# Feed-forward products among the expert units, one root for both tiles of the state layer, phase sums in PSUM, filling products before the last turns

**Profile.** One profiled execution on the slowest core, in us unless ns is written; L12 is line 12 of the kernel. 1 busy time (PEld: TensorE's weight loads), 2 busy tenths in 40 slices (PEclk: granted clock), 3 DMA queues, 4 the chain that ended last, 5 costly groups with the idle time before them and its releaser, 6 DMA issues.

```text
span 282.7 us, 3647 instructions; the slowest of 8 cores (277.8 to 282.7 us)
## 1 busy us (share of the span) xinstructions
PE 237.4 (84%) x1252; PEld 183.3 (65%) x1252; DVE 200.7 (71%) x609; ACT 114.9 (41%) x204; POOL 75.0 (27%) x78
## 2 busy tenths in 40 slices
PE   3798989999899979999979959983499969957555
PEld 2666767777688868988858836872346854434454
DVE  4689978967247643466654596477979499888994
ACT  2253434666322232332422363753467144681211
POOL 0000000300192398000599300003230002258430
PEclk9999999999999998999999995997759988985957
DMA  6999200000040000000000000000000000000001
GB/s 133 287 316 361 97 0 2 1 1 2 0 167 2 0 0 0 2 1 2 0 0 0 2 1 0 0 3 0 1 0 0 2 1 0 0 0 0 0 2 38
DMA packets 2035, 10.09 MB, mean 36 GB/s; under 512 B 352, under 2 KB 736, under 8 KB 1504
## 3 DMA queue, kind: packets, MB, share of 16 engines
q1 hardware_dynamic: 2016, 9.86, 11.1%
HBM read 9.59 MB, written 0.26 MB: 35 GB/s over the span
## 4 chain that ended last, share of the span: by engine, by line
PE 62%; DVE 23%; ACT 6%; POOL 3%; DMA 3%; issue 2%; SPq 0%; DVEq 0%; POOLq 0%
PE bank L730 9%; PE bank L717 5%; PE bank L719 5%; PE bank L718 5%; PE bank L445 3%; DMA W<-pack_dram 3%; PE bank L1545 2%; PE bank L515 2%; PE bank L509 2%; PE bank L1089 2%; PE bank L472 2%; PE bank L500 2%; POOL SR L1035 1%; DVE STAT L595 1%; PE bank L1132 1%
## 5 line engine op out<-in xcount | busy, mean ns | idle before, releaser
L946 DVE TENSOR_TENSOR SR<-SR,bank 128x512 f32<-128x512 f32 x32 | 22.0, 688 | 38.1 <-ACT SR L860 35.2
L860 ACT ACTIVATE SR<-bank 128x512 f32<-128x512 f32 x32 | 19.1, 597 | 61.2 <-PE bank L719 56.1
L730 PEld LDWEIGHTS bank<-W,SR 128*128 128x128 f32 x256 | 33.3, 195 | 3.1 <-issue 1.2
L730 PE MATMUL bank<-W,SR 128*128 128x128 f32 x256 | 34.0, 278 | 0.0
L717 PE MATMUL bank<-xl,w12h 128*128 128x512 f32 x64 | 28.2, 441 | 1.9 <-POOL w12l L1000 1.9
L1000 POOL TENSOR_TENSOR w12l<-W,w12h 128x1024 fp32r<-128x1024 f32 x4 | 9.4, 2372 | 73.2 <-ACT w12h L543 50.3
L719 PE MATMUL bank<-xh,w12h 128*128 128x512 f32 x64 | 25.8, 404 | 0.0
L718 PE MATMUL bank<-xh,w12l 128*128 128x512 f32 x64 | 25.4, 397 | 0.0
L873 DVE SCALAR_TENSOR_TENSOR TOK<-bank,ROUTE,TOK 128x128 f32<-128x128 f32 x64 | 18.0, 344 | 3.2 <-PE bank L730 3.0
L445 PEld LDWEIGHTS bank<-W,SR 128*128 128x128 f32 x96 | 11.7, 141 | 9.7 <-issue 7.2
L445 PE MATMUL bank<-W,SR 128*128 128x128 f32 x96 | 14.4, 273 | 1.1 <-DVE SR L670 1.1
(11 more groups left out here) (402 smaller groups left out, 590.9 us busy)
## 6 DMA issues: line engine op xcount, KB each, us to landing
W<-pack_dram SPq DMA_DIRECT2D x1, 3072.0 KB, 25.5
W<-pack_dram SPq DMA_DIRECT2D x1, 1546.5 KB, 17.5
TOK<-ints_dram SPq DMA_DIRECT2D x1, 1152.0 KB, 6.4
TOK<-tok_dram SPq DMA_DIRECT2D x1, 1024.0 KB, 11.8
W<-pack_dram SPq DMA_DIRECT2D x1, 581.5 KB, 7.3
TOK<-tok_dram SPq DMA_DIRECT2D x2, 256.0 KB, 5.4
TOK<-tok_dram SPq DMA_DIRECT2D x1, 512.0 KB, 9.3
SIN<-phase_dram SPq DMA_DIRECT2D x1, 512.0 KB, 12.4
```

What stands on the lines that cost most here:

```text
L730: p = pe.matmul(blk(bank[6 + m % 2], i), blk(gt[k % 3], i), w("w3", 256 * (m % E) + 128 * c, 256 * (m % E) + 128 * c + 128), start=(c == 0 ...
L860: act.activation(sil[c], bank[2 + 2 * c][:], ACT.Silu).then_inc(act_done, step(ma, f"sil.{k}"))
L946: dve.tensor_tensor(gt[k % 3], sil[c], bank[3 + 2 * c][:], ALU.mult).then_inc(dve_done, step(md, f"gated.{k}"))
```

**Old kernel.**

- time, median of 2 runs: 283.8 us (283.79 to 283.8)
- the profiled execution: 284.46 us, span 282.7 us on core 2
- busy shares: PE 84%, DVE 71%, ACT 41%, POOL 27%
- chain of waits, by engine: PE 62%, DVE 23%, ACT 6%, POOL 3%
- last expert product down: ends at 164 us of the span
- state layer's first product on mixed values: starts at 205 us
- phase layer's norm: statistics at 226 us
- granted TensorE clock, 255 to 260 us: 0.50

**Task.**

```python
# four layers, each: xn = _layernorm(x); x = x + attn(xn) + ffn(xn)
# layer 0 ffn: 8 experts, h12 = x @ w12; silu(h1) * h2; @ w3; weighted sum
# layer 1 attn: elu features, KV = K^T V, context = Q KV / Z;  layer 1 and 2 ffn:
gate = jnp.einsum('bsd,hd->bsh', x, wg)      # hidden 384: three blocks of 128
up = jnp.einsum('bsd,hd->bsh', x, wu)
h = jax.nn.silu(gate) * up
return jnp.einsum('bsh,dh->bsd', h, wd)
# layer 2 attn ("state"): norm again, 3-tap mix, tanh/sigmoid projections, scan over time
# layer 3 attn ("phase"):
pos_ret = (pos_cos * pos_mem_cos + pos_sin * pos_mem_sin) / sqrtD
kv_ret = (key_cos * kv_mem_cos + key_sin * kv_mem_sin) / (jnp.sqrt(gate_cumsum) * sqrtD)
blended = bw[..., 0:1] * pos_ret + bw[..., 1:2] * kv_ret
ln = (blended - mu) / jnp.sqrt(var + 1e-05) * ln_g + ln_b
return x + ln @ Wo + bo
# layer 3 ffn: gate, up and down products on values rounded to FP4 in blocks of 16
```

**Modification.** The three up-products of the linear layer's first tile move into the expert stage (`up` among the units 29 to 31), their SiLU and gating with them. The linear layer's later up-products stand earlier on TensorE. Both tiles of the state layer's norm share one root, taken after the linear layer's end; the mix of both tiles comes before the feed-forward block, whose first two up-products move behind the projections. In the phase layer the two addends of each sum are multiplied by `IWO` one after the other into the same bank, the position pair before the second half of the gate products; the absolute values move from VectorE to ScalarE. Ten and six filling products (`keep_busy`, their results unused) stand ahead of the two last turns.

```diff
+            def up(c, after):
+                gate, at_ = 2 + 2 * (c % 2), 128 * c
+                pe.wait_ge(dve_done, done(md, after))
+                for to, a in ((bank[gate], at_), (bank[gate + 1], at_ + FH)):
+                    pe.matmul(to[:], FW[:, a:a + 128], xlow[0][:], start=True, stop=False)
+                    m = pe.matmul(to[:], FW[:, a:a + 128], xhigh[0][:], start=False, stop=True)
+                m.then_inc(pe_done, step(mp, f"gu{c}.0"))
...
-                if k >= 2:
+                if k >= 30:
+                    pe.wait_ge(dve_done, done(md, f"fh{k - 30}.0"))
+                elif k >= 2:
                     pe.wait_ge(dve_done, done(md, f"gated.{k - 2}"))
                 product(bank[2 + 2 * c], w12h, w12l, 512 * e + 128 * c, (xh0[t], xl0[t]), True, True)
...
-                if k >= 2:
+                if 2 <= k < 30:
                     down(k - 2)
-            down(sets[-2])
-            down(sets[-1])
+                if k == 29:
+                    up(0, "gated.28")
+                    down(28)
+                    up(1, "gated.29")
+                elif k >= 30:
+                    down(k - 1)
+            up(2, "gated.30")
+            down(31)
...
+                if k == 29:
+                    for c in range(2):
+                        act.wait_ge(pe_done, done(mp, f"gu{c}.0"))
+                        act.activation(fsil[c], bank[2 + 2 * c][:], ACT.Silu, scale=1.0 / 127.0).then_inc(act_done, step(ma, f"fs{c}.0"))
...
+                if k == 29:
+                    for c in range(2):
+                        dve.wait_ge(act_done, done(ma, f"fs{c}.0"))
+                        dve.scalar_tensor_tensor(fh[1][0][c], bank[3 + 2 * c][:], 1.0 / 127.0 ** 2, fsil[c], ALU.mult, ALU.mult)\
+                           .then_inc(dve_done, step(md, f"fh{c}.0"))
...
             pe.wait_ge(dve_done, done(md, "gated.31"))
-            up(0, 0)
-            pe.wait_ge(dve_done, done(ad, "comb.15"))
-            up(1, 0)
+            for c in range(2):
+                ffn_down(pe, ap, ad, 1, 0, c, bank[4], c == 0, False)
             pe.wait_ge(dve_done, done(ad, "xn.1"))
             transposes(pe, ap, "tx.1", lambda i: blk(XNT, 4 + i), bank[1])
             pe.wait_ge(act_done, done(aa, "xn.1"))
+            pe.wait_ge(dve_done, done(ad, "fh2.0"))
             for h in range(2):
                 for i in (2 * h, 2 * h + 1):
                     m = pe.matmul(bank[3 - h][:, 256 * (i % 2):256 * (i % 2) + 256], blk(xn[1], i), WKV, start=True, stop=True)
...
-            up(2, 0)
-            pe.wait_ge(dve_done, done(ad, "kvb.0"))
-            for c in range(2):
-                ffn_down(pe, ap, ad, 1, 0, c, bank[3], c == 0, False)
+            ffn_down(pe, ap, ad, 1, 0, 2, bank[4], False, True)
             up(0, 1)
+            pe.wait_ge(dve_done, done(ad, "xd.0"))
+            up(1, 1)
             pe.wait_ge(dve_done, done(ad, "q2.0"))
             pe.wait_ge(dve_done, done(ad, "kf.0"))
             for n in range(8):
...
-            ffn_down(pe, ap, ad, 1, 0, 2, bank[3], False, True)
+            up(2, 1)
             pe.wait_ge(dve_done, done(ad, "m"))
             pe.wait_ge(dve_done, done(ad, "q2.1"))
             context(0)
-            up(1, 1)
             ffn_down(pe, ap, ad, 1, 1, 0, bank[0], True, False)
-            up(2, 1)
             pe.wait_ge(dve_done, done(ad, "fh1.1"))
             context(1)
...
+            act.wait_ge(pe_done, done(mp, "gu2.0"))
+            act.wait_ge(dve_done, done(md, "fh0.0"))
+            act.activation(fsil[0], bank[2][:], ACT.Silu, scale=1.0 / 127.0).then_inc(act_done, step(aa, "fs2.0"))
             query(0)
             features(0)
-            ffn_scalar(act, ap, aa, ad, 1, 0, 0)
-            ffn_scalar(act, ap, aa, ad, 1, 1, 0)
...
+            dve.wait_ge(act_done, done(aa, "fs2.0"))
+            count(dve.scalar_tensor_tensor(fh[1][0][2], bank[3][:], 1.0 / 127.0 ** 2, fsil[0], ALU.mult, ALU.mult), "fh2.0")
...
+            update(0)
...
-            gated(2, 0)
...
             gated(0, 1)
-            update(0)
+            gated(1, 1)
             context(0)
-            gated(1, 1)
             gated(2, 1)
-            state_norm(dve, ad, 0)
+            dve.wait_ge(dve_done, done(ad, "x.0"))
+            statistics_of(dve, ad, "s0bn", 0)
             update(1)
             context(1)
...
+            dve.wait_ge(dve_done, done(ad, "x.1"))
...
+            b, q, r = RT[:, 7, 0:8], RT[:, 6, 0:16], RY[:, 0:16]
+            count(dve.tensor_tensor(b, RT[:, 4, 0:8], RT[:, 5, 0:8], ALU.add), "sb")
+            dve.wait_ge(dve_done, done(ad, "sb"))
+            count(dve.tensor_scalar(q[:, 0:8], b, 128.0 * EPS, None, ALU.add), "sq1")
+            count(dve.tensor_scalar(q[:, 8:16], b, 1.0 + EPS, 128.0 * EPS * EPS, ALU.mult, ALU.add), "sq")
+            dve.wait_ge(dve_done, done(ad, "sq"))
+            for _ in root_steps(dve, ad, "s", q, r, 16):
                 pass
...
-            turned(0)
-            pe.wait_ge(dve_done, done(bd, "low.0"))
-            up(0, 0)
-            up(1, 0)
             for t in range(2):
                 pe.wait_ge(dve_done, done(bd, f"h.{t}"))
                 transposes(pe, bp, f"th.{t}", lambda i: blk(XHT[t], i), bank[TH[t]])
+            turned(0)
             states(0)
             project(0)
+            turned(1)
             states(1)
-            pe.wait_ge(dve_done, done(bd, "fh0.0"))
-            turned(1)
+            pe.wait_ge(dve_done, done(bd, "low.0"))
+            up(0, 0)
             project(1)
             pe.wait_ge(dve_done, done(bd, "low.1"))
+            up(1, 0)
...
 
             normalised(0)
-            high(0)
-            ffn_scalar(act, bp, ba, bd, 2, 0, 0)
             first_tap(0)
             edges(1)
             first_tap(1)
             edges(0)
-            ffn_scalar(act, bp, ba, bd, 2, 1, 0)
+            high(0)
...
             states(1)
+            ffn_scalar(act, bp, ba, bd, 2, 0, 0)
             gates(1)
-            for c, t in ((2, 0), (0, 1), (1, 1), (2, 1)):
+            for c, t in ((1, 0), (2, 0), (0, 1), (1, 1), (2, 1)):
                 ffn_scalar(act, bp, ba, bd, 2, c, t)
...
 
-            low_half(0)
-            normalise(dve, bd, "h.0", 0, XHT[0], mean_t(0), r2_t(0))
-            state_norm(dve, bd, 1)
-            normalise(dve, bd, "h.1", 1, XHT[1], mean_t(1), r2_t(1))
-            gated(0, 0)
+            dve.wait_ge(pool_done, done(wl, "clip"))
+            for t in range(2):
+                normalise(dve, bd, f"h.{t}", t, XHT[t], mean_t(t), r2_t(t))
             taps(0)
             taps(1)
+            low_half(0)
             scan(0)
-            gated(1, 0)
             low_half(1)
             rest(0)
             scan(1)
+            gated(0, 0)
             rest(1)
+            gated(1, 0)
             gate(0)
             gated(2, 0)
...
+            def part_of(to, terms, name, last):
+
+                pe.wait_ge(dve_done, done(cd, name))
+                for i in range(4):
+                    m = pe.matmul(half_bank(to, i), blk(terms, i), IWO[:], start=(not last and i % 2 == 0), stop=(last and i % 2 == 1))
+                return m
...
             gate_up(1)
+            part_of(PB, rc3, "rc", False)
+            part_of(PB, rs3, "rs", True).then_inc(pe_done, step(cp, "pos"))
             pe.wait_ge(dve_done, done(cd, "fh0"))
             gate_up(2)
             pe.wait_ge(dve_done, done(cd, "fh1"))
...
             pe.wait_ge(act_done, done(ca, "gcol"))
-            pe.wait_ge(dve_done, done(cd, "ksum"))
-            for i in range(4):
-                m = pe.matmul(half_bank(KB, i), blk(ksum3, i), IWO[:], start=True, stop=True)
-                if i % 2:
-                    m.then_inc(pe_done, step(cp, f"ret.{i // 2}"))
-            pe.wait_ge(act_done, done(ca, "xqt"))
-            pe.wait_ge(dve_done, done(cd, "pos"))
-            for i in range(4):
-                m = pe.matmul(half_bank(PB, i), blk(pos3, i), IWO[:], start=True, stop=True)
-            m.then_inc(pe_done, step(cp, "pos"))
+            part_of(KB, tc3, "tc", False)
+            part_of(KB, ts3, "ts", True).then_inc(pe_done, step(cp, "ret"))
             pe.wait_ge(dve_done, done(cd, "fh3"))
+            keep_busy(pe, 10, bank[0])
             pe.wait_ge(pool_done, done(cl, "h_out.0"))
             for c in range(3):
                 turn(c, 0)
             down(0)
+            keep_busy(pe, 6, bank[6])
...
             act.wait_ge(dve_done, done(cd, "nb"))
...
             key(0)
...
             value_gate(1)
...
+                    act.wait_ge(pe_done, done(cp, "pos"))
+                    act.wait_ge(dve_done, done(cd, "w0"))
+                    for j in range(4):
+                        m = act.activation(pw4[:, j, :], half_bank(PB, j), ACT.Copy, scale=w0c[:, j:j + 1])
+                    count(m, "pw")
             for part in range(2):
                 for c in range(3):
...
-            absolute(1)
```

(81 more changed lines are left out.)

**Forecast.** Limits differed by stage: TensorE in the experts, late SiLUs and roots ending the linear layer. Experts and state -2.5, phase layer -0.1, end -0.4 us: 283.8 - 3.0 = 280.8 us, between 277.8 and 283.2.

**Outcome.** The kernel now needs 1.2% less time.

The changed kernel takes 279.7 us (median of 11 executions) against 283.44 us for the kernel before (10 executions): a ratio of 0.9884, 95% interval 0.9852 to 0.9915. It is faster by 1.2%, and within 2%. Each ratio is to executions of the kernel before that were timed beside it.

What follows compares the result with a forecast made beforehand.

Steps and rivals of the forecast that it cites:

- The gate products still start cold after the scans: Phase layer: early position product spares little, VectorE still has rounding before the blend, gate products stay cold; -0.1 us.
- Up-products among the experts, 2.8 us later: Expert stage, TensorE the chain: twelve 128x512 products of 0.23 us each move the units' end back by 2.8 us.
- One root for both tiles, first state product 7.5 us earlier: Linear layer's end: one root from near 190 to near 192.6, first state product at 197.5 instead of 205.0.
- Two more up-blocks in the state layer's stretch, 1.9 to 3 us: TensorE's stretch after 205: eight products at 0.23 to 0.43 us cost 1.9 to 3 us, counted as 2.2.
- Experts and state layer together, -2.5 us: Sum up to the phase layer: 2.8 - 7.5 + 2.2 = -2.5 us.
- Filling products, -0.4 us, with a possible delay of about 1 us: Last turn and product down: filling could halve them (-1.8 us) or delay the turn about 1 us; counted -0.4.
- The way to no gain, 283.9 us: Expert units wait for banks (3.5 us), state stretch stays cold (+3 us), six filling products delay last turn 1.3 us.

**Why the prediction was right, and why its steps were not.**

The prediction was 280.8 us, a gain of 3.0 us; measured were 279.7 us and a ratio of 0.9884 (0.9852 to 0.9915), 3.3 us of 283.8. The time lay in the range, and that was luck. 2.5 of the 3.0 us were booked on the experts and the state layer, whose stages gave 0.3 us up to the phase layer; 0.5 us, its end included, was booked on the phase layer, which became 2.2 us shorter on the median core and 3.7 us on the slowest (47.9 to 44.2 us). The two errors nearly cancelled.

**The main cause.** The gain hangs on where the position products stand in the phase layer. With them put back behind the key products, and all else of the change kept, the kernel took 283.29 us, 1.0039 of the kernel before timed beside it, where the changed kernel has 0.9884. In their new place they fill 3.6 us of a gap in which TensorE had idled for 5.16 us. TensorE has two clocks here, 1.2 and 2.4 GHz: the granted clock from 255 to 260 us was 0.50 before and 1.00 after, and the gate products took about 0.76 us a pair of passes instead of 1.38.

Four cases separate the clock from VectorE's load, by the start of the rounding of the hidden values after the third gate pair, read on one core of each. It was 6.03 us in the kernel before. It was 4.77 us with eight filling products put into the same gap and nothing else changed: a high clock, but VectorE busy without a break. It was 6.03 us again on the slowest core with the position products late, where VectorE had as few operations as in the changed kernel, but the clock was low. It was 3.61 us with both. So less work on VectorE pays only at the high clock. Not all of the loss with the late products is clock: the blend then also waits 3.58 us for them, behind the sums' 32 passes, of which the kernel before had only 16. The two shares were not separated.

The Trainium skill, TensorE: Matmul & The Clock Gate, section "Why this matters for your kernels", advises against long idle gaps between bursts of matmuls; this trace agrees, with a clock of 0.50 behind a gap of 5.16 us and 1.00 behind one of 1.65 us. On four of the eight cores of the kernel before, the clock was also low behind gaps of only 1.78 and 0.69 us.

**"The gate products still start cold after the scans": false.** This was the step that failed. The prediction saw that the position products moved ahead of these products, and didn't ask what they do to the gap. It counted 0.1 us for the phase layer. From its first product to the first turn, the median of the cores fell from 38.2 to 35.3 us, 2.9 us.

**Up-products among the experts, 2.8 us later: nearly right.** The twelve products cost 0.23 us each, as read. On the median core the linear layer's last key product started 3.2 us later.

**One root for both tiles, first state product 7.5 us earlier: right mechanism, too large.** From the key product to the first state product it was 33.7 us before and 27.4 after, 6.3 us less. The linear layer's last SiLU came at 186.35 us on the slowest core, 183 on the old scale, near the 184 expected. The root's statistics began at 192.84 us, about where the prediction had put them with the experts' delay, but the root took 3.8 us (to 196.60) instead of the 2.6 counted, and the eight normalisations behind it 3.13 us, where two times four had taken 2.1 us before.

**Two more up-blocks in the state layer's stretch, 1.9 to 3 us: right in size.** It grew from 26.5 to 29.3 us, 2.8 us, of which 1.1 us is TensorE waiting for VectorE's first gated block; 2.2 us were counted. The upper bound was reckoned too low: eight products of 0.43 us are 3.4 us, not 3.

**Experts and state layer together, -2.5 us: not shown, and too large by the stages.** The three errors add up to -0.3 us at the phase layer's first product. With the changes of the experts, the linear and the state layer alone, the stages behind it were nearly as before, except that none of six cores had the 15.2 to 15.6 us stretch to the first gate pair that four of eight cores showed before. Over whole spans this part is worth 1.35 us (278.95 to 277.6 us, median of the cores with a mean clock of at least 0.91), so the larger share of its gain is probably the steadier clock at the start of the phase layer and not the shorter chain. That is read from traces and was not tried by itself.

**Filling products, -0.4 us, with a possible delay of about 1 us: about nothing.** The last turn and its product down fell from 3.8 to 2.5 us, but the six filling products, 2.78 us in all, held up the last turn: first to last turn took 6.3 us instead of 4.9. Without any filling product the kernel took 278.81 us, 0.9879 of the kernel before, against 0.9884 with them, and the end took 2.5 us on all eight cores all the same. They bought nothing. By the traces they cost 1.3 us, from the phase layer's first product to the end 44.0 us against 42.7; the ratios don't show it.

**The way to no gain, 283.9 us: did not come, one term of it did.** The six filling products did hold up the last turn, by 1.3 to 1.4 us, as it says. Its terms (3.5 and 3 us lost, 7.5 and 0.1 gained, 1.3 lost) give 284.0 us.

**What to carry to other kernels.**

Look for stages where TensorE stands idle while VectorE scans or rounds, and read the granted clock behind the gap: independent products that have to be done anyway are worth more in the gap than behind it, here 279.7 against 283.29 us for sixteen passes moved. A faster engine pays only until the next one is full: the clock alone gave 1.26 us at the rounding, and the rest came only with fewer operations on VectorE. Filling products need a length that ends before the work they prepare. Time the kernel without them too: here the first turn then ran low, and it cost nothing.

**What the runs showed of the hardware.**

The clock does not fall at the same place on all cores. Before the change four of eight cores needed 15.2 to 15.6 us from the phase layer's first product to the first gate pair and the others 13.9, with the same instructions; the slowest core, which sets the time, was one of the four. After the change all eight took 14.1 us. TensorE at the start of that stretch, on the slowest core before, then on the slowest after:

```profile
230.80 0.66 PE L299 MATMUL bank<-W,XNT 128*128 128x128 f32 x4 [1.78 <-ACT XNT L1664]
232.15 2.08 PE L1541 MATMUL bank<-XS,W 128*128 128x512 f32 x2 [0.69 <-ACT XS L1643]
```

```profile
230.14 0.66 PE L297 MATMUL bank<-W,XNT 128*128 128x128 f32 x4 [1.78 <-ACT XNT L1688]
231.48 1.12 PE L1558 MATMUL bank<-XS,W 128*128 128x512 f32 x2 [0.69 <-ACT XS L1663]
```

The gaps are the same, 1.78 and 0.69 us. The same two products took 2.08 us before and 1.12 after; the granted clock from 225 to 235 us was 0.83 and 1.00. What makes the difference is not shown.

And a burst that starts low need not stay low: without filling products the first turn took 1.51 us behind 6.51 us of idle time, and the last one, 4.9 us later, 0.88 us.
